# Two routed blocks prepared ahead of their stage, a second bank for the second layer, and the last batch's expert rows added early

### Which function is being tuned?

```python
def _L0_ffn_ref(x, W_router, W_up, W_down, W_sh_up, W_sh_down):
    x_flat = x.reshape(-1, Dd)
    topk_probs, topk_idx = jax.lax.top_k(jax.nn.sigmoid(x_flat @ W_router), TOPK)
    topk_probs = topk_probs / (jnp.sum(topk_probs, axis=-1, keepdims=True) + 1e-06)
    combine = jnp.zeros((N, E)).at[jnp.arange(N)[:, None], topk_idx].add(topk_probs)
    out = sq_relu(x_flat @ W_sh_up) @ W_sh_down
    for e in range(E):
        h = sq_relu(x_flat @ W_up[e])
        out = out + combine[:, e:e + 1] * (h @ W_down[e])
xn = _layernorm(x, axis=-1)
x = x + _L0_attn_ref(xn, qkv_w, qkv_b, proj_w, proj_b) + _L0_ffn_ref(xn, W_router, ...)
```

### What does the change do?

1. *Blocks 0 and 1 ahead of the stage.* ACT rounds their weights at the end of slots 6 and 7 of iteration 8, DVE takes the remainders in slots 0 and 1 of iteration 9 (`block_high`, `block_low`). In slot 7 of iteration 9 PE transposes pair 0 into `pbank` before the last shared matmuls and pair 1 into `s_half[0]` behind them (`turn_early`); ACT splits both at the start of the stage, DVE takes the remainders on either side of `add_batch`. `pair_hi` and `pair_lo` have two buffers for that. The steps leave these parts out for p = 0 and 1 (`later_block`). PE's wait for `add_batch` moves from the start of the stage to its second block.
2. *Second layer in two banks.* Results go to `pbank` and `s_half[1]` in turn (`down_home`), so the second layer of block p-1 waits for the result of block p-3. The first scores of iteration 10 wait for the result of block 37.
3. *The last batch.* In slot 5 of iteration 15 DVE adds batch 15's expert rows to its residual (`merge_last`); nothing is left behind L1060. The shared second layer of batch 15 is issued as two, four and two matmuls in slots 1, 3 and 4.

```diff
+        early_home = (pbank[:], s_half[0])
+        down_home = (pbank[:], s_half[1])
+        def later_block(p):
+            return has(p) and (not isinstance(p, int) or p > 1)
...
+            def block_high(c, loads, slot):
+                act.wait_ge(block_w_loaded[slot], loads * 16)
+                nc.scalar.activation(block_hi[:, c % 2, :], block_w[:, slot, :], ACT.Copy).then_inc(block_hi_ready, 1)
...
+                    if b == ROUTED_AT - 1 and j >= SLOTS - 2:
+                        block_high(j - (SLOTS - 2), 1, j - (SLOTS - 2))
...
             def step(p, i, c):
-                if has(p + 1):
+                if later_block(p + 1):
...
+                if c == -1:
+                    for q in range(2):
+                        act.wait_ge(pair_turned, q + 1)
+                        nc.scalar.activation(pair_hi[:, q, :], early_home[q][:, 0:2 * P], ACT.Copy).then_inc(pair_hi_ready, 1)
...
-                    nc.scalar.activation(ys[:, 2 * r:2 * r + 2, :].rearrange("p k d -> p (k d)"), pbank[:, 0:2 * D],
+                    nc.scalar.activation(ys[:, 2 * r:2 * r + 2, :].rearrange("p k d -> p (k d)"), down_home[r][:, 0:2 * D],
...
+            def merge_last():
+                c = B - 1
+                dve.wait_ge(resid_biased, c + 1)
+                dve.wait_ge(rows_gathered[c % RING], (c // RING + 1) * 16)
+                for k in range(2):
+                    for t in range(TT):
+                        o = resid[:, c % 2, t * D:t * D + D]
+                        ins = nc.vector.scalar_tensor_tensor(out=o, in0=gathered[:, c % RING, 2 * t + k, :], scalar=chosen_rows[:, k, c * TT + t:c * TT + t + 1],
+                                                             in1=o, op0=ALU.mult, op1=ALU.add)
+                        ins.then_inc(last_merged, 1)
+                    dve.wait_ge(last_merged, TT * (k + 1))
...
+                    if b == ROUTED_AT and j < 2:
+                        block_low(j, j)
+                    if b == B - 1 and j == 5:
+                        merge_last()
+                    if (b, j) == (ROUTED_AT, 7):
+                        early_low(0)
                     if j == 7 and F:
                         add_batch(b - 1)
+                    if (b, j) == (ROUTED_AT, 7):
+                        early_low(1)
...
-            for c in range(LAST + 1, B):
-                first_expert(c)
-                second_expert(c)
...
+            def turn_early(q):
+                if q == 0:
+                    pe.wait_ge(v_ready, ROUTED_AT + 2)
+                else:
+                    pe.wait_ge(maxes_ready, (ROUTED_AT + 2) * SLOTS)
+                pe.wait_ge(pair_loaded[q], 16)
+                for k in range(2):
+                    ins = nc.tensor.transpose(early_home[q][:, k * P:k * P + P], xs[q][:, k, 0:D], ident[:])
+                ins.then_inc(pair_turned, 1)
...
+                    if (b, j) == (ROUTED_AT + 1, 0):
+                        pe.wait_ge(result_ready, PAIRS - 1)
...
-                    if j in (1, 3) and b == B:
-                        last_down(j // 2)
+                    if b == B and j == 1:
+                        last_down(0, 2)
+                    if b == B and j == 3:
+                        last_down(2, 6)
...
+                        if b == B:
+                            last_down(6, 8)
...
+                    if (b, j) == (ROUTED_AT, 7):
+                        turn_early(0)
                     if j == 7 and F and A:
                         down_and_project(b - 1, 1)
+                    if (b, j) == (ROUTED_AT, 7):
+                        turn_early(1)
...
+                    if c == 1:
+                        pe.wait_ge(batch_added, ROUTED_AT)
...
-                    wait_any(result_ready, p - 1)
+                    wait_any(result_ready, p - 2)
...
-                            ins = nc.tensor.matmul(pbank[:, k * D:k * D + D], hr[:, (c - 1) % 2, m, k * P:k * P + P],
+                            ins = nc.tensor.matmul(down_home[(c - 1) % 2][:, k * D:k * D + D], hr[:, (c - 1) % 2, m, k * P:k * P + P],
```

More of the change, by code:

```diff
@@ L793, in step @@
             def step(p, i, c):
[L794 to L795 removed]
+                if later_block(p + 1):
                     wait_any(block_up_done, p * 2)
[L798 removed]
+                    block_high(c + 1, i + (c + 1) // 4 + 1, (c + 1) % 4)
+                if c == -1:
+                    for q in range(2):
+                        act.wait_ge(pair_turned, q + 1)
+                        nc.scalar.activation(pair_hi[:, q, :], early_home[q][:, 0:2 * P], ACT.Copy).then_inc(pair_hi_ready, 1)
                 def block_relus(k):
@@ L805, in step @@
                     block_relus(0)
-                if has(p + 1):
+                if later_block(p + 1):
                     act.wait_ge(pair_turned, p + 2)
-                    nc.scalar.activation(pair_hi[:].rearrange("p k d -> p (k d)"), s_half[0][:, 0:2 * P],
-                                         ACT.Copy).then_inc(pair_hi_ready, 1)
+                    nc.scalar.activation(pair_hi[:, (c + 1) % 2, :], s_half[0][:, 0:2 * P], ACT.Copy).then_inc(pair_hi_ready, 1)
                 if has(p):
@@ L1077, in second_expert, with block_low, early_low @@
                 ins.then_inc(late_final, 1)
+            def block_low(p, c):
+                dve.wait_ge(block_hi_ready, p + 1)
+                nc.vector.tensor_tensor(block_lo[:, c % 2, :], block_w[:, c % 4, :],
+                                        block_hi[:, c % 2, :].bitcast(F32), ALU.subtract).then_inc(block_lo_ready, 1)
+            def early_low(q):
+                dve.wait_ge(pair_hi_ready, q + 1)
+                nc.vector.tensor_tensor(pair_lo[:, q, :], early_home[q][:, 0:2 * P], pair_hi[:, q, :].bitcast(F32),
+                                        ALU.subtract).then_inc(pair_lo_ready, 1)
             def body(b):
@@ L1115, in step @@
             def step(p, i, c):
-                if has(p + 1):
-                    dve.wait_ge(block_hi_ready, p + 2)
-                    nc.vector.tensor_tensor(block_lo[:, (c + 1) % 2, :], block_w[:, (c + 1) % 4, :],
-                                            block_hi[:, (c + 1) % 2, :].bitcast(F32), ALU.subtract).then_inc(block_lo_ready, 1)
+                if later_block(p + 1):
+                    block_low(p + 1, c + 1)
                 def block_squares(k):
@@ L1275, in last_up, with last_down @@
                 ins.then_inc(last_up_done, 1)
-            def last_down(t):
+            def last_down(n0, n1):
                 pe.wait_ge(last_squared, 2)
-                for k in range(HC):
+                for t, k in [divmod(n, HC) for n in range(n0, n1)]:
                     nc.tensor.matmul(s_half[t][:, 0:D], last_hidden[:, k, t * P:t * P + P], down_w[:, 0, k, :],
                                      start=k == 0, stop=False)
+            def turn_early(q):
[7 more added lines that the diff above has]
+                ins.then_inc(pair_turned, 1)
             def last_project():
@@ L1446, in step @@
                     wait_any(block_relu_ready, p * 2 - 2)
-                    xh, xl = (a[:].rearrange("p k d -> p (k d)") for a in (pair_hi, pair_lo))
+                    xh, xl = pair_hi[:, c % 2, :], pair_lo[:, c % 2, :]
                     for m in range(HC):
```

15 lines of the change are left out of this document (6 added, 9 removed).

### What does the profiler show before the change?

How to read it: one execution, slowest core, us unless ns; L and a number is a source line. 1 busy time by engine, 2 the same in 40 slices (tenths; PEclk the granted TensorE clock), 3 DMA queues, 4 the chain that set the end, 5 groups by cost and what they waited for, 6 DMA issues and landing times.

```text
span 450.1 us, 12543 instructions
## 1 busy us (share of the span) xinstructions
PE 427.7 (95%) x4347; PEld 341.4 (76%) x4348; DVE 334.3 (74%) x625; ACT 293.2 (65%) x517; POOL 241.3 (54%) x358
## 2 busy tenths in 40 slices
PE   8989869999999999998999999999998999999996
PEld 7977726666666666665899999999998666666664
DVE  7786795888898888888666666666664788888723
ACT  1451645687678768877666766666664876876782
POOL 6064000766666555663277777677887556733320
PEclk9998965999999999999999999999999999999999
DMA  8384101054235435324455455554541452553120
GB/s 227 102 372 170 53 32 50 31 167 155 67 109 166 128 90 200 115 66 132 118 156 163 149 151 164 153 148 132 149 138 43 135 155 75 182 165 103 43 61 23
DMA packets 56322, 56.72 MB, mean 126 GB/s; under 512 B 6514, under 2 KB 46196, under 8 KB 55764
## 3 DMA queue, kind: packets, MB, share of 16 engines
q1 hardware_dynamic: 51060, 41.61, 31.3%
q0 software_dynamic: 4544, 9.35, 6.3%
q10 hardware_dynamic: 672, 5.15, 2.7%
HBM read 26.65 MB, written 16.59 MB: 96 GB/s over the span
## 4 chain that ended last, share of the span: by engine, by line
PE 84%; DVE 9%; issue 2%; DMA 2%; ACT 1%; SPq 1%; POOL 0%; DVEq 0%; POOLq 0%; ACTq 0%
PE pbank L1465 15%; PE obank L1320 13%; PE sbank L1345 12%; PE fbank L1263 7%; PE fbank L1151 4%; PE fbank L1152 3%; PE fbank L1153 3%; DVE maxes L1011 3%; PE wbank L1292 2%; PE tbank L1151 2%; PE pbank L1151 2%; PE tbank L1153 2%; PE tbank L1152 2%; PE sbank L1457 2%; PE obank L1179 2%
## 5 line engine op out<-in xcount | busy, mean ns | idle before, releaser
L1011 DVE TENSOR_REDUCE maxes<-sbank 128x4 f32<-128x1024 f32 x128 | 156.8, 1225 | 44.1 <-PE sbank L1345 39.4
L765 ACT ACTIVATE probs<-tbank 128x1024 f32<-128x1024 f32 x128 | 130.8, 1022 | 66.1 <-PE tbank L1350 64.4
L572 POOL DMA_INDIRECT answers<-gathered,block_rows x78 | 80.4, 1030 | 38.4 <-ACT gathered L817 22.7
L541 POOL DMA_INDIRECT tagged<-X,place_of x64 | 63.1, 985 | 33.5 <-PE tbank L1350 21.7
L1465 PE MATMUL pbank<-down_w,probs 128*128 x624 | 76.2, 275 | 1.4 <-ACT gathered L817 1.4
L1345 PEld LDWEIGHTS sbank<-k_bands,q_bands 31*128 31x128 f32 x512 | 39.8, 189 | 45.8 <-DVE maxes L1011 35.0
L1345 PE MATMUL sbank<-k_bands,q_bands 31*128 31x256 f32 x512 | 65.9, 334 | 8.8 <-DVE maxes L1011 7.6
L1465 PEld LDWEIGHTS pbank<-down_w,probs 128*128 128x128 f32 x624 | 72.7, 192 | 1.6 <-issue 1.6
L1320 PE MATMUL obank<-probs,v_ones 128*32 128x256 f32 x1024 | 70.9, 396 | 0.0
L1350 PE MATMUL tbank<-q_bands,k_bands 32*128 32x256 f32 x512 | 65.7, 335 | 0.3 <-ACT probs L765 0.3
L1118 DVE TENSOR_TENSOR block_lo<-block_w,block_hi 128x512 fp32r<-128x512 f32 x39 | 27.0, 692 | 41.4 <-ACT block_hi L798 41.3
(11 more groups left out here) (193 smaller groups left out, 901.7 us busy)
## 6 DMA issues: line engine op xcount, KB each, us to landing
block_w<-in_w_up SPq DMA_DIRECT2D x39, 256.0 KB, 2.7
q_bands<-part_hi SPq DMA_DIRECT2D x32, 128.0 KB
k_bands<-part_hi SPq DMA_DIRECT2D x32, 128.0 KB
tagged<-q_bands ACTq DMA_DIRECT2D x1, 4096.0 KB, 12.0
gathered<-answers SPq DMA_DIRECT2D x16, 256.0 KB, 4.0
gathered<-tagged SPq DMA_DIRECT2D x30, 129.0 KB, 2.2
q_bands<-part_lo SPq DMA_DIRECT2D x16, 128.0 KB
k_bands<-part_lo SPq DMA_DIRECT2D x16, 128.0 KB
```

The costliest lines, as they stand in the source:

```text
L541: pool.indirect_dma_start(out=tagged, out_offset=bass.IndirectOffsetOnAxis(ap=place_of[:, k, tile:tile + 1], axis=0), in_=X[:, tile, :], i ...
L572: pool.indirect_dma_start(out=answers, out_offset=bass.IndirectOffsetOnAxis(ap=block_rows[:, (p - 1) % 4, k:k + 1], axis=0), in_=ys[:, (p ...
L765: nc.scalar.activation(probs[:, j % 4, :], tbank[:], ACT.Exp, scale=SCALE).then_inc(exps_ready, 1)
L1011: nc.vector.tensor_reduce(maxes[:, g // 2, :, 2 * pair:2 * pair + 2, g % 2].rearrange("p t q -> p q t"), sbank[:].rearrange("p (q t k) -> ...
```

### How long did it take before?

| | us |
|---|---|
| runs | 448.91, 451.05, 446.98; median 448.91 |
| profiled execution | 452.23 |
| its span | 450.1 |
| PE busy | 427.7 (95%) |
| DVE busy | 334.3 (74%) |
| ACT busy | 293.2 (65%) |
| POOL busy | 241.3 (54%) |
| routed stage (first transposes to last second layer) | 212.3 to 349.4 |

### Did it help?

Run time went down by 1.4%.

The changed kernel takes 445.17 us (median of 6 runs, 442.38 to 449.16), the kernel before in the same comparison 450.63 (446.98 to 455.07). The ratio is 0.9859, 95% interval 0.9818 to 0.9901. Two later comparisons of the same two kernels gave 0.9915 (0.9871 to 0.9959) and 0.9882 (0.9826 to 0.9937).

What follows compares the result with a forecast made beforehand. PE was taken to bound the routed stage at 3.40 us a block, leaving only its edges: entry 2.95, exit 0.35 and end 1.5 sum to 4.8 us, from median 448.91 to 444.1 us; range 442.0 to 446.5, about 8 in 10.

Steps and rivals of the forecast that it cites:

- Entry: Start of routed stage: blocks 0 and 1 prepared early remove three PE stalls of 0.93 us; gain 2.95 us.
- U(0): First layer of block 0 on PE (T: transposes, D: second layer); to start at about 212.05 us instead of 213.65.
- T(1): Block 1's transposes on PE, moved to slot 7 of iteration 9 behind the row maxima; 211.6 to 211.8 us.
- Cover for what moved: Iterations 8 and 9: early weight roundings and remainders fit idle time; uncovered, ACT's would cost up to 1.6 us, DVE's 1.4.
- the port of that rival: Iteration 9: SBUF exclusion with POOL holds both block_low 0.80 us each, up to 1.5 lost; 445.6 us, chance 0.05.
- Exit: Stage end into iteration 10: last second layer starts 1.4 us earlier, but POOL's store limits the gain to 0.35 us.
- End: Last batch: early merge saves 1.30 us after the residual sum, the split shared second layer 0.2 (bounds 0 to 0.48).
- Stage: Routed stage between its edges: PE stays the bound at 3.40 us a block as before.
- POOL keeps up at the exit: Rival at the stage's exit: block 36's store is early, exit gives 1.6 us; 442.9 us, chance 0.20.
- POOL becomes the bound: Rival in the routed stage: POOL's pace limits PE, gain gone at 3.60 us a block; about 454.5 at 3.75; chance 0.04.
- the exit gives nothing: Rival at the exit: last result's copy or the gathers hold iteration 10 back as before; 444.5 us, chance 0.15.
- the early turn comes too late: Rival at the entry: pair 0 lands after PE reaches its transposes, entry gives only 1.45 us; 445.6 us, chance 0.11.

Runs made afterwards that it cites:

- e5: Changed kernel with PE's register loads for blocks 0 and 1 and four waits moved to slot 6 of iteration 9, two waits dropped; ratio to kernel before 0.9911.
- e13: Changed kernel with register loads and waits moved to slot 6 and last result's copy behind iteration 10's first exponential, repeat run; 445.84 us, ratio to kernel before 0.9815.
- e6: Changed kernel with 97 fulfilled waits added to TensorE's program over iterations 0 to 8, so its code is fetched at other times; ratio to kernel before 0.9917.
- e9: Changed kernel with register loads and waits moved to slot 6 and last result's copy behind iteration 10's first exponential, first run; 443.95 us, ratio to kernel before 0.9793.
- e7: Changed kernel with the early turns of blocks 0 and 1 undone, early weights, two banks and end part kept; ratio to kernel before 0.9975.
- e4_after: The changed kernel run again without any edit, giving its second profile; ratio to kernel before 0.9915.
- e8: Changed kernel with ACT's copy of the last block's result moved behind the exponential of slot 0 of iteration 10; ratio to kernel before 0.9895.

### Why the prediction came out as it did

The sum came out near, 4.8 us against 3.8 to 4.6 by landmarks and 3.8 to 6.3 by ratios, but not by its own steps, and partly by luck: the entry fell short by 0.9 to 1.2 us, the exit, the end and the rest made up a part of that, and the spread of the runs hides what is left.

- **Entry, 2.95 forecast, 1.8 to 2.1 measured: mis-sized, with two causes left out.** U(0) was put 1.94 us after the start of slot 7's maxima (212.05 less 210.11); the changed kernel has 3.14, 3.14 and 2.86 (208.64 less 205.78). The timeline sum of operands was right to 0.05: with the register loads and waits out of the way and pair 1 in time, U(0) came at 1.90 and 1.89 and D(0) at 5.06 and 5.01 (e5, e13), where 5.09 was forecast. What failed is the step that let U(0) start when its operand is ready: TensorE's queue had a microsecond of its own to do behind T(1), which in the kernel before lay in the stalls of 0.93 on either side of T(0). And the margin was checked for pair 0 (0.4 us, which held in the three profiles of the changed kernel, though not in e6 and e9, where the loads went out later) but not for pair 1, whose landing the earlier T(1) now waits for. The text's own test, "It is wrong if a wait stands before U(0) or U(1)", caught it.
- **Cover for what moved: right.** The weights' early preparation delayed nothing: from the row maxima of slot 6 of iteration 8 to those of slot 7 of iteration 9 pass 17.11 us in the kernel before and 17.11 in the three profiles of the changed one, 17.10 in e7. Nor did either `block_low` last longer than its 0.68 us: the row of e4_after's iteration 9 reads 0.68 for both, and the first, at 198.23, began while POOL was issuing a dispatch (197.63 to 198.61). So the port of that rival, and the rule of the Trainium skill named with it ("SBUF — State Buffer", Who interferes with whom), changed nothing that shows here. The one long square of the earlier trace rows ran from 374.09 to 375.58 beside one of POOL's own sums (L551, 373.98 to 375.03), and each such square of over 0.8 us in the 14 profiles ran beside a sum of POOL's. So the length that this rival borrowed was seen beside POOL's sums, not beside its dispatches.
- **Exit, 0.35 forecast, 0.37 to 0.71 measured, 0.4 on average over all profiles: right.** D(38) moved up by 1.55, the first idle time is ended by ACT's exponential behind a copy that waits 2.02 for a store. In the single profiles the taken value was low by up to a third of a microsecond; the copy that waits for the store started 5.0 to 5.3 us after D(37), inside the bounds named (4.0 to 5.5). The upper bound, 1.6, is what e8 and e13 reach: 1.57 and 1.58.
- **End, 1.30 and 0.2 forecast: right.** 1.31 by the last store's issue, and 0.3 for the split by the distance from `out_raw` to the residual sum, inside its bounds of 0 to 0.48.
- **Stage, unchanged forecast: 0.1 longer** in each kernel with both halves of the first part (125.90 to 125.97 against 125.81 to 125.83), for which no step was named. It lies between D(0) and D(1): 3.48 to 3.52 us in these kernels, 3.38 to 3.42 in the others.
- **Rivals.** That POOL keeps up at the exit fell (the copies still wait 1.80 and 2.02); that POOL becomes the bound fell (stage 125.9). That the exit gives nothing fell (0.37 to 0.71). That the early turn comes too late was the nearest to what happened, but it named pair 0 and took only half the entry.

### What carries over to other kernels?

Where an engine is to start the moment an operand is ready, count what its own queue has to get through first (register loads, fulfilled waits): they hide in a stall and come to light when the stall goes, and moved elsewhere they aren't free (0.24 us here). When a step is moved ahead, check each transfer it reads for margin, not just the first, and over more than one execution. Where two preparations feed one instruction, moving one without the other may be worth nothing or less.

### What was not expected of the hardware?

- When one packet of code (some 16 KB: 29 of them are 0.48 MB on the page of e4_after) fell into the loads of the pairs, a load of 129 KB was late by 0.8 to 1.8 us (3.95 to 4.58 us from the first issue to the landing instead of 2.8 to 3.2), in seven profiles of seven. In e6 97 waits far ahead of the loads went with another place of the packet, so an edit far away can bring such a delay or take it away; and in e9 and e13 one and the same kernel had it at two places.
- A register load with the fulfilled waits about it stood ahead of TensorE's next matmul, which came 1.1 to 1.2 us after T(1)'s last wait; with them moved the same matmul came 0.66 to 0.67 after that wait, 0.1 behind its operand.
- A short wait can cost twice. In e5_regs the scores waited 1.57 us until 417.06; in the window of that wait and the one behind it TensorE's granted clock was 0.81 and then 0.50, and from one row maxima to the next passed 3.77 us in the slot with the wait and 3.38 in the one behind it, where the kernel before has 1.99 and 2.03. In e9, after 1.66 us, it was 3.68 and 3.56; in e8, after 1.33, the clock stayed at 1.00 and the second slot took 2.03. The windows of e5:

```profile
416.00:418.00 2.00, 0.94 (x10) 0.74 (x11) 0.23 (x1) 0.19 (x1) 1.38 (x2) 0.81 0.03 12
418.00:420.00 2.00, 2.00 (x16) 0.80 (x18) 1.59 (x2) 1.47 (x3) 0.00 (x0) 0.50 0.00 0
```
